# One norm in place of two between the stacks of an eight-core attention kernel, with a new order of calls

### What does this kernel compute?

```
def _layernorm(x, axis=-1, eps=1e-05):
    m = jnp.mean(x, axis=axis, keepdims=True)
    v = jnp.var(x, axis=axis, keepdims=True)
    return (x - m) / jnp.sqrt(v + eps)
...
    # in attention B, x is the layer norm's output:
    def rms_norm(x, gamma, size):
        nrm = jnp.sqrt(jnp.sum(x * x, axis=-1, keepdims=True))
        return x / jnp.maximum(nrm, 1e-12) * size ** 0.5 * gamma
    xn = rms_norm(x, gamma, dim)
    qkv = xn @ W_qkv
    gates = xn @ W_gates + b_gates
...
x = x + _L0_attn_a_ref(_layernorm(x), ...)
x = x + _L0_ffn_ref(_layernorm(x), ...)      # stack: 6 x (shift, attention, shift, feed-forward)
x = x + _L0_attn_b_ref(_layernorm(x), ...)   # the norm behind a norm
x = x + _L0_ffn_ref(_layernorm(x), ...)      # the same stack
```

### Which lines change?

The layer norm and the RMS norm for attention B become one: the RMS norm takes the centred tile and its variance without eps, clamps it, inverts it once, and `b_input` scales the centred tile by it. The tile between them, its square, the second sum and the first inversion are gone. The call order changes too. Each loop starts at another place of the same cycle, which by itself leaves the order of an engine's calls as it was. Beyond that:

- TensorE: `scores_mask` for the second half stands right behind that for the first, ahead of `transpose_qk(.., 2)`, and no longer right ahead of `scores(.., 1)`.
- ScalarE: the squares of the norm in the middle (`mid_squares`) stand ahead of `drain_qk(.., 0)` and no longer behind it; `take_v(.., 1)` stands behind `exps(.., 1)`, ahead of the next unit's first squares, and no longer ahead of the GELUs; `place_before(.., 0)` stands between the first and the second `take_squares`; `take_qk(.., 2)` stands behind the last `take_squares`.
- VectorE: `sum_squares(.., 2)` and `turn(.., 2)` stand a little earlier among the `qk_root` steps, `mid_keep` ahead of `add_attention`, and the gates' two calls elsewhere.
- GpSimd: the cycle alone is cut at another place.

```diff
...
     if is_ffn(_n):
         NORMS.append(("ffn", _n))
     if _n in LAST_OF_F1:
-        NORMS += [("n1", _n), ("rms", _n)]
+        NORMS.append(("rms", _n))
     if _n in B_UNITS:
         NORMS.append(("n2", _n))
 NORM_AT = {name: k for k, name in enumerate(NORMS)}
-CENTRED_AT = {name: k for k, name in enumerate(x for x in NORMS if x[0] != "rms")}
+LEAST_VAR = 1e-24 / D * 1e-5
...
                     if i == 0:
                         pe.wait_ge(x_stack, 2 * (t + 1))
-                        norm_centre(("n1", m), tile(xT, t))
+                        norm_centre(("rms", m), tile(xT, t))
                     elif i < 3:
-                        (norm_var, norm_spread)[i - 1](("n1", m))
-                    elif i < 5:
-                        (norm_var, norm_spread)[i - 3](("rms", m))
+                        (norm_var, norm_spread)[i - 1](("rms", m))
                     else:
                         gates(m + TILES)
                 elif m in B_UNITS:
...
                         (norm_var, norm_spread)[i - 1](("n2", m))
             for step in STEPS:
+                between_stacks(step - 3, 2)
+                project_qk(step - 1, 0)
+                project_qk(step - 1, 1)
+                project_qk(step - 1, 2)
+                values(step - 2, 0)
+                project_qk(step - 1, 3)
+                between_stacks(step - 3, 3)
+                values(step - 2, 1)
+                out_proj(step - 2, 0)
+                out_proj(step - 2, 1)
+                transpose_qk(step - 1, 0)
+                transpose_qk(step - 1, 1)
+                mid_centre(step - 2)
+                project_v(step - 1, 0)
+                mid_var(step - 2)
+                scores_mask(step - 1, 0)
+                scores_mask(step - 1, 1)
+                transpose_qk(step - 1, 2)
                 project_v(step - 1, 1)
                 mid_spread(step - 2)
                 scores(step - 1, 0)
                 ffn_hidden(step - 2, 1)
                 transpose_qk(step - 1, 3)
                 ffn_hidden(step - 2, 0)
-                scores_mask(step - 1, 1)
                 scores(step - 1, 1)
                 ffn_out(step - 2)
                 between_stacks(step - 2, 0)
                 between_stacks(step - 2, 1)
-                between_stacks(step - 2, 2)
-                between_stacks(step - 2, 3)
-                between_stacks(step - 2, 4)
-                project_qk(step, 0)
-                project_qk(step, 1)
-                project_qk(step, 2)
-                values(step - 1, 0)
-                project_qk(step, 3)
-                between_stacks(step - 2, 5)
-                values(step - 1, 1)
-                out_proj(step - 1, 0)
-                out_proj(step - 1, 1)
-                transpose_qk(step, 0)
-                transpose_qk(step, 1)
-                mid_centre(step - 1)
-                project_v(step, 0)
-                mid_var(step - 1)
-                scores_mask(step, 0)
-                transpose_qk(step, 2)
         @block.scalar
         def _(act):
             def square_centred(name):
-                act.wait_ge(cen_filled, CENTRED_AT[name] + 1)
+                act.wait_ge(cen_filled, NORM_AT[name] + 1)
                 act.activation(csq[:, :], mm_y, ACT.Square).then_inc(csq_done, 1)
             def square_both(k):
...
                 act.activation(gate[0:k, c, :], mm[0:k, c * 128:(c + 1) * 128], ACT.Gelu,
                                bias=b1[0:k, l, NCH + c:NCH + c + 1]).then_inc(gelu_done, 1)
-            def square_h(name, n):
-                act.wait_ge(h_set, n % TILES + 1)
-                act.activation(csq[:, :], h_tile[:, :], ACT.Square).then_inc(csq_done, 1)
             def gate_exp(n):
                 i = n - B_UNITS[0]
                 act.wait_ge(g_added, i + 1)
...
             def between_stacks(m, i):
                 if m in LAST_OF_F1:
                     if i == 0:
-                        square_centred(("n1", m))
-                    elif i == 1:
-                        square_h(("rms", m), m)
+                        square_centred(("rms", m))
                     else:
                         gate_exp(m + TILES)
                 elif m in B_UNITS and i == 0:
                     square_centred(("n2", m))
             for step in STEPS:
+                take_qk(step - 1, 3)
+                set_mid(step - 2)
+                between_stacks(step - 3, 1)
+                mid_squares(step - 2)
+                drain_qk(step - 1, 0)
+                drain_qk(step - 1, 1)
+                drain_qk(step - 1, 2)
+                take_v(step - 1, 0)
+                gelu(step - 2, 0)
+                drain_qk(step - 1, 3)
+                gelu(step - 2, 1)
+                gelu(step - 2, 2)
+                exps(step - 1, 0)
+                set_next(step - 2)
                 between_stacks(step - 2, 0)
                 exps(step - 1, 1)
-                between_stacks(step - 2, 1)
+                take_v(step - 1, 1)
+                take_qk(step, 0)
                 take_squares(step, 0)
+                place_before(step - 1, 0)
+                take_qk(step, 1)
                 take_squares(step, 1)
-                place_before(step - 1, 0)
-                take_qk(step, 0)
-                take_qk(step, 1)
-                take_qk(step, 2)
                 place_before(step - 1, 1)
                 take_squares(step, 2)
                 outputs(step - 1, 0)
-                take_qk(step, 3)
                 take_squares(step, 3)
+                take_qk(step, 2)
                 outputs(step - 1, 1)
-                set_mid(step - 1)
-                between_stacks(step - 2, 2)
-                drain_qk(step, 0)
-                mid_squares(step - 1)
-                drain_qk(step, 1)
-                drain_qk(step, 2)
-                take_v(step, 0)
-                take_v(step, 1)
-                gelu(step - 1, 0)
-                drain_qk(step, 3)
-                gelu(step - 1, 1)
-                gelu(step - 1, 2)
-                exps(step, 0)
-                set_next(step - 1)
         @block.vector
         def _(dve):
...
                     wait(dve, spread_done, k)
                     if name[0] == "rms":
-                        dve.tensor_scalar(pv_var, pv_var, 1e-24 / D, None, ALU.max).then_inc(clamped, 1)
+                        dve.tensor_scalar(pv_var, pv_var, LEAST_VAR, None, ALU.max).then_inc(clamped, 1)
                         dve.wait_ge(clamped, name[1] % TILES + 1)
                     guess(pv_var, rstd[:, :]).then_inc(rstd_steps, 1)
                     return
...
                 for i in range(LN_STEPS):
                     norm_root_step(name, i)
-            def norm_scale(name, dst, done, by=1):
+            def norm_scale_shifted(name, t):
                 dve.wait_ge(spread_done, NORM_AT[name] + 1)
-                dve.wait_ge(cen_set, CENTRED_AT[name] + 1)
-                dve.tensor_tensor(dst, cen[:, :], pv_spread, ALU.mult).then_inc(done, by)
-            def norm_scale_shifted(name, t):
-                dve.wait_ge(spread_done, NORM_AT[name] + 1)
-                dve.wait_ge(cen_set, CENTRED_AT[name] + 1)
+                dve.wait_ge(cen_set, NORM_AT[name] + 1)
                 for dst, c, s in zip(halves(x_in, t), both(cen), both(pv_spread)):
                     dve.tensor_tensor(dst, c, s, ALU.mult).then_inc(in_set, 1)
...
             def b_input(m):
                 dve.wait_ge(spread_done, NORM_AT[("rms", m)] + 1)
-                dve.scalar_tensor_tensor(out=tile(xb_in, m % TILES), in0=h_tile[:, :], scalar=gamma, in1=pv_spread,
+                dve.wait_ge(cen_set, NORM_AT[("rms", m)] + 1)
+                dve.scalar_tensor_tensor(out=tile(xb_in, m % TILES), in0=cen[:, :], scalar=gamma, in1=pv_spread,
                                          op0=ALU.mult, op1=ALU.mult).then_inc(in_set, 2)
             def b_gates(m):
...
                     add_stack(m)
                 if m in LAST_OF_F1:
                     if i == 1:
-                        norm_keep(("n1", m))
+                        norm_keep(("rms", m))
                     elif i == 2:
-                        norm_root(("n1", m))
-                    elif i == 3:
-                        norm_scale(("n1", m), h_tile[:, :], h_set)
-                    elif i == 4:
                         norm_root(("rms", m))
-                    elif i > 4:
-                        (b_input, b_gates, b_gates_plus)[i - 5](m)
+                    elif i > 2:
+                        (b_input, b_gates, b_gates_plus)[i - 3](m)
                 if m in B_UNITS:
                     if i == 1:
                         norm_keep(("n2", m))
...
                         norm_scale_shifted(("n2", m), m % TILES)
             for step in STEPS:
-                ffn_offset(step - 2)
-                scores_max(step - 1, 0)
-                scores_less_max(step - 1, 0)
-                ffn_gated(step - 2, 0)
-                ffn_gated(step - 2, 1)
```

(61 more changed lines are left out.)

### Where does the old version spend its time?

How to read it: one execution, slowest core, us unless ns; L and a number is a source line. 1 busy time by engine, 2 the same in 40 slices (tenths; PEclk the granted TensorE clock), 3 DMA queues, 4 the chain that set the end, 5 groups by cost and what they waited for, 6 DMA issues and landing times.

```text
span 640.1 us, 14283 instructions; the slowest of 8 cores (638.6 to 640.1 us)
## 1 busy us (share of the span) xinstructions
PE 530.2 (83%) x5020; PEld 361.2 (56%) x5020; DVE 480.6 (75%) x1275; ACT 437.0 (68%) x852; POOL 369.2 (58%) x471
## 2 busy tenths in 40 slices
PE   4677998898889888986968879888988898889865
PEld 3433675576556655754735536655755566557554
DVE  2366789889888888886252978888888888888952
ACT  1025777877787778774746557778777877787762
POOL 6245577558656865582030755865586568556830
PEclk9988999999999999997969889999999999999977
DMA  8600112022021120110201021120220211100000
GB/s 238 212 1 1 68 68 100 2 91 77 2 101 68 67 86 16 68 67 2 100 2 67 2 100 68 68 97 6 72 98 2 101 67 67 35 2 2 2 6 4
DMA packets 6118, 36.76 MB, mean 57 GB/s; under 512 B 672, under 2 KB 928, under 8 KB 2592
## 3 DMA queue, kind: packets, MB, share of 16 engines
q1 hardware_dynamic: 6048, 35.86, 16.3%
HBM read 35.73 MB, written 0.13 MB: 56 GB/s over the span
## 4 chain that ended last, share of the span: by engine, by line
PE 54%; DVE 24%; issue 10%; ACT 7%; POOL 3%; DMA 2%; DVEq 0%; POOLq 0%; ACTq 0%; SPq 0%
PE sc L467 8%; PE pj L415 7%; DVE turned L982 6%; PE mm L520 5%; PE tp L441 5%; DVE ssq L938 4%; PE pj L428 4%; PE mm L546 3%; PE mm L534 3%; PE pv L497 3%; PE pv L534 3%; DVE prT L1027 3%; PE sc L497 2%; DVE sums L1005 2%; PE mm L369 2%
## 5 line engine op out<-in xcount | busy, mean ns | idle before, releaser
L1211 POOL TENSOR_TENSOR pr<-pr,rs 128x512 f32<-128x512 f32 x52 | 54.1, 1043 | 205.4 <-DVE rs L1019 205.4
L415 PE MATMUL pj<-attn_w,x_in 128*128 128x512 f32 x192 | 107.2, 664 | 51.7 <-DVE turned L982 30.8
L1237 POOL TENSOR_TENSOR rot<-turned 128x512 f32<-128x512 f32 x96 | 121.2, 1273 | 22.0 <-DVE turned L982 18.9
L982 DVE TENSOR_TENSOR turned<-pj,tabs 128x1024 f32<-128x1024 f32 x96 | 116.4, 1213 | 4.2 <-ACT sq L678 3.9
L1246 POOL TENSOR_TENSOR rot<-rot,rn 128x512 f32<-128x512 f32 x96 | 99.1, 1043 | 9.5 <-DVE rn L838 7.7
L678 ACT ACTIVATE sq<-pj 128x512 f32<-128x512 f32 x96 | 57.3, 598 | 46.5 <-PE pj L415 43.4
L1224 POOL COPY dense<-prT 32x256 f32<-32x256 f32 x208 | 82.2, 395 | 10.0 <-DVE prT L1027 0.4
L415 PEld LDWEIGHTS pj<-attn_w,x_in 128*128 128x128 f32 x192 | 32.2, 198 | 95.3 <-DVE turned L982 56.5
L721 ACT ACTIVATE dense<-prT 32x256 f32<-32x256 f32 x156 | 64.8, 416 | 6.8 <-DVE prT L1027 4.7
L441 PE MATMUL tp<-early_sb,rot 128*128 128x128 f32 x416 | 62.7, 280 | 7.3 <-POOL rot L1246 5.9
L701 ACT ACTIVATE kT<-tp 64x512 f32<-64x512 f32 x104 | 61.4, 590 | 8.1 <-PE tp L441 6.9
(11 more groups left out here) (157 smaller groups left out, 970.3 us busy)
## 6 DMA issues: line engine op xcount, KB each, us to landing
attn_w<-attn_w SPq DMA_DIRECT2D x26, 1024.0 KB, 5.8
ffn_w<-ffn_w SPq DMA_DIRECT2D x12, 533.0 KB, 3.7
late_sb<-late SPq DMA_DIRECT2D x1, 1547.5 KB, 10.1
early_sb<-early SPq DMA_DIRECT2D x1, 321.0 KB, 3.5
out<-out_sb SPq DMA_DIRECT2D x2, 64.0 KB, 1.5
```

The lines of the kernel that those rows point to most:

```text
L415: pe.matmul(pj[j % 2][:, :], x, w_qk(layer)[:, j * 512:(j + 1) * 512], start=True, stop=True).then_inc(pj_filled, 1)
L982: dve.tensor_tensor(turned[:, j, :, :].rearrange("p k (h c) -> p k h c", c=DH), by_head(pj[j % 2][:, :]).unsqueeze(1).to_broadcast([128, 2 ...
L1237: pool.tensor_tensor(dst, by_cos, by_sin[:, :, ::-1, :], ALU.add).then_inc(added, 1)
```

### What were the times without the change?

| what | value |
|---|---|
| time, median of 3 runs | 642.97 us (642.13 to 643.0) |
| profiled execution | 641.99 us, its span 640.1 us |
| spans of the 8 cores | 638.6 to 640.1 us |
| busy share of the span | PE 83%, DVE 75%, ACT 68%, POOL 58% |
| chain that ended last, by engine | PE 54%, DVE 24%, issue 10%, ACT 7% |
| stretch 294 to 302 us | granted clock 0.58, PE busy 3.44 of 8.00 us |
| stretch 326 to 334 us | granted clock 0.50, PE busy 4.00 of 8.00 us |
| page, ScalarE L701 and L697 copies of `tp` | kT 590 ns, two for each call; qT about 600 ns |
| page, ScalarE L721, one copy out of `prT` | 416 ns, three or four for each call |

### Faster or slower?

Faster: a run takes 1.5% less time than it did.

The new kernel takes 632.72 us (median of 4 runs, 631.8 to 633.99) against 642.6 us before: ratio 0.9848, 95% interval 0.9828 to 0.9867, or 9.9 us faster. The forecast was 639.4 us, with a range of 635.0 to 643.6 us; the time lies outside it.

The account below looks back on a forecast made before the run. Between the stacks only the norms' chain was taken to set the time. 643.0 less 7.2 for the norms plus 3.6 for the new order gave 639.4 us, range 635.0 to 643.6 us.

Parts of the forecast that it names:

- the price of the new order: In the stacks: the new call order makes each of 24 units about 0.15 us longer on average, 3.6 us.
- what follows the norms has slack: Between the stacks: the stretch behind the norms moves up with them, since placing the weights has slack there.
- The norms' chain: Between the stacks: one scale replaces two, freeing 3.6 us on the path for each of two tiles, 7.2 us.
- The middle norm's square ahead of the first drain: ScalarE, each unit: waiting for the centring ends the drains near 200.7 us, so scores come about 0.17 us later.
- The earlier mask: Each unit: moving the second half's mask earlier on TensorE gives back some 0.1 us.
- The placing ahead of the second squares: ScalarE, odd tiles: placing weights ahead of the second squares costs another estimated 0.15 us.
- the strongest case on the slow side: Late ScalarE drains and late value copy cost 0.4 us a unit, 9.6 us: 645.4 us; slower 0.16.

### Why was the prediction wrong?

The forecast was 639.4 us: 7.2 us saved by the norms, 3.6 us lost by the new order. Measured are 632.7 us, 9.9 us faster. The step that failed is the price of the new order: it was forecast as a loss of 0.15 us a unit and is a gain of 0.18. A second step failed too, that what follows the norms has slack, though the total does not show it. The cause of the outcome is in two parts that help each other. Between the stacks the kernel takes 74.6 us where it took 82.3 (on the core whose lines are shown), since the projection of attention B waits for one norm and not for two and the new order can use that. And each pair of units in the stacks takes 42.75 us where it took 43.12, about 4.4 us if all 12 pairs gain it, since a mask on TensorE and a placing of attention weights on ScalarE were moved to earlier places.

**The norms' chain: right in mechanism, a little high in size.** The forecast was 3.6 us for each tile, the distance between the two scales less the clamp. In the trace attention B's input follows the stack's addition after 4.61 us on the first tile and 4.41 us on the second, where it took 7.94 on both: 3.3 and 3.5 us less. With what follows, both tiles make 7.7 us in the new kernel, near the forecast's 7.2, but that is in part luck: with the same norm in the old order they make 5.9 us on the same core, and the rest is the new order's.

**"What follows has slack": wrong in the old order.** The forecast let the stretch behind the norms move up by the full amount. With the one norm alone and the old order the kernel took 639.1 us, only 3.2 us less. There ScalarE copies B's first projection 4.07 us after B's input, behind the placing of the attention weights, and TensorE waits for that copy; the product of weights and values comes 0.6 us later after the input than before. The slack was there before only because the chain of two norms was long: the placing had ended a microsecond before the copy could start. In the new order the copies of B's first two projections (`take_qk(.., 0)` and `(.., 1)`) stand ahead of the first and the second placing. The diff has this move, but the list of moves beside it names only the third copy, and the forecast gave it no term. With it the copy starts 2.53 us after the input, and on the same core, with near the same clock (0.83 over 20 us in both), the stretch between the stacks is 74.6 us and not 76.4. Of these 1.8 us, 0.7 us on each tile lie between B's input and the values (5.05 and 5.08 us where it was 5.78 and 5.75). The Trainium skill says, in "PSUM — Partial Sum Buffer", section "Engine vs sequencer instructions", that ScalarE's queue is strictly first in, first out. The trace of the kernel with one norm in the old order agrees: the copy starts at 300.42 us, when the placing that began at 299.14 and took 1.26 us has ended, though its projection was ready.

**The clock was not in the sum.** TensorE is idle for most of the norms' chain (before, it was busy for 3.44 of the 8.00 us from 294 to 302 us), and its granted clock falls to the lower of its two levels, 1.2 GHz, for 10.2 us on each of the two occasions before and for 6.9 us in the new kernel, on the core whose lines are shown. The Trainium skill, "TensorE: Matmul & The Clock Gate", section "HAM oscillation — how this bites in real kernels", describes matmuls behind an idle gap that run at the throttled clock; the trace agrees: right behind the chain, with one norm in the old order, four matmuls of B's projection took 3.75 us, where four of the same shape in the stacks took 1.96 us. The mean clock over 15 us is 0.66 before and 0.77 after. With the one norm alone in the old order four of the eight cores took 78.9 to 80.4 us between the stacks, the others 76.4 to 76.5; one of the slow four, with 10.4 us at the lower clock each time, stood against a fast one with 6.8 us. As the slowest core is the metric, this hid a good part of the norms' gain: the median core gained 4.2 us, the time 3.2. Changed singly, norm and order gave 3.2 us (95%: 2.3 to 4.2) and 3.0 us (1.9 to 4.0); together they gave 9.9 (8.5 to 11.1). Some 3.7 us of the result are in neither part alone. On the median core the same count is 4.2, 4.1 and 10.3 us, and 2.0 us are in neither part alone; that fits the 1.8 us which the order gives between the stacks once there is one norm, while with two norms it gave nothing there. The other 1.7 us or so are in how far the slowest core stands from the median one. That this is the clock is likely from the four slow cores, but no run changed the clock alone.

**The order's price: wrong sign.** The new order with both norms kept took 639.35 us, 3.0 us faster, where the forecast's terms made it 3.6 us slower. Three terms were priced.

- *The middle norm's square ahead of the first drain, 0.17 us a unit.* This was mis-sized. The waiting of one microsecond on ScalarE is there, but the scores came 0.03 us later. The durations in the forecast (0.28, 1.20, 1.18, 0.60 us from 197.36) add up to 200.62 us and not to "near 200.7", and the drain starts 0.17 us after the square's start, although the square lasts 0.28 us: the old timeline showed that too (197.62 and 197.79). TensorE was busy until 200.59 us in any case, with the value projection and the spreading of the middle norm. With the square put back behind the drain a pair of units became 0.03 us shorter. That kernel took 630.5 us, less than the new one's 632.7, but the intervals overlap and the units explain only some 0.4 us of it.
- *The earlier mask, 0.1 us.* This was right: with the mask put back every unit was 0.12 us longer. Its matmul of 0.38 us had stood between the feed-forward matmuls and the second scores; moved, it stands there no longer.
- *The placing ahead of the second squares, 0.15 us lost on every other unit.* This had the wrong sign, and it is the term that failed in kind. The second turn on VectorE does start 0.22 us later, as forecast. But in these units VectorE wasn't what ended last. These lines of the timeline of the kernel before show values (L497) that wait for the placing, and a middle norm whose root (L826) starts when TensorE's variance (L364, done at 220.58 us) is there. The unit's last turn ends 11.12 us after its first one in the other units of this kind (11.50 in the one shown), and the variance 11.57 us after it, so VectorE had 0.45 us to spare:

```profile
211.62 1.09 PE L497 MATMUL pv<-dense,v 128*64 128x128 f32 x16 [0.24 <-ACT dense L721]
...
220.20 0.38 PE L364 MATMUL pv<-early_sb,csq 128*128 128x1 f32 x2
...
220.62 0.16 DVE L826 TENSOR_SCALAR rstd<-pv 128x1 int32<-128x1 int32 x1
```

The new kernel's timeline has for the same places, in a unit whose first turn is at 206.44 (before: 209.01), so 2.57 us earlier, these lines:

```profile
208.88 1.09 PE L500 MATMUL pv<-dense,v 128*64 128x128 f32 x16
208.95 1.22 DVE L969 TENSOR_TENSOR turned<-pj,tabs 128x1024 f32<-128x1024 f32 x1
...
217.25 0.36 PE L367 MATMUL pv<-early_sb,csq 128*128 128x1 f32 x2
...
217.68 0.15 DVE L818 TENSOR_SCALAR rstd<-pv 128x1 int32<-128x1 int32 x1
```

Counted from the unit's first turn, the values start 0.17 us and the root 0.37 us earlier, while the second turn starts 0.22 us later (before: 211.30). With the placing alone put back in the new kernel, these units took 21.95 us and not 21.56, and the kernel 638.2 us. With only the mask and the placing moved in the kernel before, its pairs of units took 42.76 us, like those of the full new order, and the placing's share in the longer units is about 0.11 us by estimate (0.23 us gained, less the mask's 0.12). So the two moves are sufficient for the order's gain in the stacks; the other moves of the new order (the value copy, the square, VectorE's turns) come to zero in sum there. So the strongest case on the slow side, 0.4 us a unit for late drains and a late value copy, did not come about. In these runs the value copy cost time only where the placing stood behind the second squares.

Of the three terms one was right, one too large by 0.14 us, and one wrong in sign. In sum, a loss of 0.15 us a unit was forecast, and a gain of 0.18 us measured.

### What carries over to other kernels?

Where units of two kinds take turns, read the path of each kind: a call that costs time on the engine that looks busiest can pay on the path that ends last, and here a copy moved ahead of a square gave 0.39 us in every second unit of the new order, and about 0.11 us in the old one. What a move is worth depends on the order around it. A chain that is cut short between stages gives its time only if the calls behind it are in an order that can use it, so try the cut and the order together as well as alone. Where the slowest core is the metric, look at the granted clock of every core around the shortened stretch, not only at one.

### What did the hardware show that was not expected?

The same program had stretches at the lower clock of two lengths on different cores of one run: with the one norm in the old order, 6.8 us on core 6 and 10.4 us on core 5 for the same work, worth 4.0 us between the stacks (76.40 and 80.44 us). On ScalarE a square of 128x128 shown with 0.28 us is followed by the next activation 0.17 us after its start; sums of the shown durations overprice a row of short activations.
